# Weight loads in long rows, a fused first down projection, a later state stage, and one comparison moved from VectorE to GpSimd

**Profiler page.** How to read it: one execution, slowest core, us unless ns; L and a number is a source line. 1 busy time by engine, 2 the same in 40 slices (tenths; PEclk the granted TensorE clock), 3 DMA queues, 4 the chain that set the end, 5 groups by cost and what they waited for, 6 DMA issues and landing times.

```text
span 2075.6 us, 34868 instructions; the slowest of 8 cores (2058.2 to 2075.6 us)
## 1 busy us (share of the span) xinstructions
PE 1916.7 (92%) x11554; PEld 1130.0 (54%) x11554; DVE 1215.2 (59%) x1881; ACT 685.4 (33%) x1534; POOL 474.7 (23%) x915
## 2 busy tenths in 40 slices
PE   2559998999999999999999899999999999999998
PEld 1436666656766677666777344444444444444443
DVE  3124545447777777777775466555556565555563
ACT  2113545542222222222221244333344443333342
POOL 3001111113344334443441011111111111111110
PEclk9779999999999999999999999999999999999999
DMA  9995665854354444444341864333333344433322
GB/s 168 133 162 125 192 156 157 198 153 104 114 142 121 125 100 131 136 127 131 105 120 53 221 140 92 92 92 87 81 76 78 91 92 92 92 92 79 77 73 68
DMA packets 311346, 242.11 MB, mean 117 GB/s; under 512 B 238848, under 2 KB 260352, under 8 KB 311040
## 3 DMA queue, kind: packets, MB, share of 16 engines
q1 hardware_dynamic: 266816, 146.83, 29.6%
q0 software_dynamic: 25920, 59.49, 13.6%
q10 hardware_dynamic: 18432, 33.56, 6.1%
HBM read 149.36 MB, written 50.33 MB: 96 GB/s over the span
## 4 chain that ended last, share of the span: by engine, by line
PE 62%; DMA 16%; DVE 7%; issue 5%; POOL 5%; ACT 2%; another core or an unknown queue 2%; SPq 1%; ACTq 0%; DVEq 0%; POOLq 0%
PE psO L781 21%; PE psG L766 16%; PE psG L700 14%; PE psBU L766 5%; PE psO L715 4%; DMA UT<-R 4%; DMA TQ<-f2T 2%; DMA TQ<-f1T 2%; DMA w3sb<-w3T 2%; DMA f1h<-TO 2%; PE psBU L668 2%; PE psO L680 1%; DMA xqh<-R 1%; DVE SM L805 1%
## 5 line engine op out<-in xcount | busy, mean ns | idle before, releaser
L781 PE MATMUL psO<-f2q,HQT 128*128 128x512 fp8e4 x2048 | 448.9, 380 | 2.3 <-DMA HQT<-HQ 2.3
L700 PE MATMUL psG<-ZT,w1sb 128*128 128x256 bf16 (+1 forms) x2816 | 373.5, 277 | 48.0 <-DMA w3sb<-w3T 30.3
L700 PE MATMUL psG<-ZT,w3sb 128*128 128x256 bf16 (+1 forms) x2816 | 369.2, 275 | 0.0
L766 PE MATMUL psG<-f1q,XQT 128*128 128x512 fp8e4 x1536 | 347.6, 383 | 11.5 <-DVE PRE L1009 9.7
L715 PE MATMUL psO<-w2sb,GV 128*128 128x512 bf16 (+1 forms) x1408 | 321.5, 382 | 20.7 <-DMA w2sb<-w2T 20.7
L781 PEld LDWEIGHTS psO<-f2q,HQT 128*128 128x128 bf16 x2048 | 200.5, 98 | 245.7 <-issue 5.1
L700 PEld LDWEIGHTS psG<-ZT,w1sb 128*128 128x128 bf16 (+1 forms) x2816 | 275.5, 99 | 100.7 <-issue 59.7
L641 ACT ACTIVATE H<-PRE 128x512 f16<-128x512 f32 x256 | 161.0, 629 | 475.7 <-DVE PRE L1009 474.1
L700 PEld LDWEIGHTS psG<-ZT,w3sb 128*128 128x128 bf16 (+1 forms) x2816 | 278.6, 99 | 33.8
L571 ACT ACTIVATE GS<-psG 128x256 bf16<-128x256 f32 x352 | 133.8, 381 | 490.0 <-PE psG L700 484.2
L868 DVE TENSOR_TENSOR GV<-GS,psG 128x256 bf16<-128x256 bf16 x352 | 146.1, 417 | 224.4 <-ACT GS L571 223.0
(11 more groups left out here) (86 smaller groups left out, 1454.8 us busy)
## 6 DMA issues: line engine op xcount, KB each, us to landing
X<-x SPq DMA_DIRECT2D x32, 512.0 KB, 4.5
TQ<-f1T ACTq DMA_DIRECT2D x64, 256.0 KB, 4.1
xoh<-X SPq DMA_DIRECT2D x32, 512.0 KB, 4.1
TQ<-f2T ACTq DMA_DIRECT2D x64, 256.0 KB, 4.3
TQ<-f1T POOLq DMA_DIRECT2D x64, 256.0 KB, 3.9
TQ<-f2T POOLq DMA_DIRECT2D x64, 256.0 KB, 3.7
XO<-xoh SPq DMA_DIRECT2D x32, 512.0 KB, 3.6
out<-XO SPq DMA_DIRECT2D x32, 512.0 KB, 3.2
```

What stands on the lines that cost most here:

```text
L700: mm = e.matmul(psG[n % 3][0:fsz, k * TT:(k + 1) * TT], w[:, c, off:off + fsz], ZT[:, c, :], start=(c == 0), stop=(c == NC - 1))
L766: mm = e.matmul(PS6[n % 4][:], XQT[i % 3][:, c, :], f1q[:, c, g * 512:(g + 1) * 512], start=(c == 0), stop=(c == NC - 1))
L781: mm = e.matmul(psO[i % 2][:, h * 512:(h + 1) * 512], HQT[i % 2][:, fc, :], f2q[:, fc, h * 512:(h + 1) * 512], start=(fc == 0), stop=(fc = ...
```

**Old kernel.**

| | before |
|---|---|
| median of 3 runs | 2078.96 us (2075.62 to 2208.32) |
| profiled execution, its own time | 2077.1 us |
| its span, slowest core (2) | 2075.6 us; all cores 2058.2 to 2075.6 us |
| busy: TensorE, VectorE, ScalarE, GpSimd | 1916.7, 1215.2, 685.4, 474.7 us |
| 20 to 40 us: TensorE busy; share of the 16 DMA engines; GB/s | 9.17 us; 1.08; 168 |
| 100 to 120 us | 10.71 us; 1.35; 136 |
| 140 to 165 us | 7.43 us; 0.91; 135 |
| 165 to 200 us | 35.00 us; 0.49; 133 |

**Reference program.**

```
x = x + attn(layernorm(x)):
    u    = rmsnorm(x)*w;  Bu = u @ B_w.T            # 1024 -> 256
    h_t  = sigmoid(log_lambda)*h_(t-1) + Bu_t       # scan over the rows
    x    = x + h @ C_w.T + D_skip*u
    z    = rmsnorm(x)*w
    x    = x + (silu(z @ w1.T) * (z @ w3.T)) @ w2.T # 1024 -> 2736 -> 1024
x = x + ffn(layernorm(x)):
    bitlinear(x, w) = act_quant(rmsnorm(x)) @ weight_quant(w).T + b
    x    = bitlinear(gelu(bitlinear(x, w1)), w2)    # 1024 -> 4096 -> 1024
weight_quant(w): scale = 1/mean|w|; clip(round(w*scale), -1, 1)/scale
```

**Change tried.**

- The host lays w1 and w3 out so that a group's weights of one partition are one row, w1 and w3 together, and the groups become six instead of four; w2 likewise in four groups instead of two. Group 0 holds 2 steps, not 6, and no longer waits for the load of `bwT`.
- The down projection of tile 0 goes through the steps once and serves both halves of the rows in each (`down_0`), waiting for a group of w2 as it comes to it. The other tiles keep `down`.
- The state stage of the next tile comes one step later: `bu` after step 15, `y` after 18 and 19, and what follows on ScalarE, VectorE and GpSimd with it.
- The upper comparison of each ternary piece is made by GpSimd (`above`), one piece ahead and into a bf16 tile, where VectorE made it into an fp8 tile. There is still one tile TM.
- At the end of a tile, the statistics of the second half's output come after the first multiply of the next tile on VectorE instead of before it (`stats_out`).
- At the turn to the second stage, the first transposed load of its input and the loads of the biases are issued ahead of the loads of f1q instead of behind them.

```diff
-GROUPS = [(0, 6), (6, 12), (12, 18), (18, 22)]
+GROUPS = [(0, 2), (2, 5), (5, 9), (9, 13), (13, 17), (17, 22)]
+GROUP2 = [(0, 6), (6, 12), (12, 17), (17, 22)]
 # sync_prog, last tile
                 q.wait_ge(d_ts[1], 16 * (NPC // 2))
+                turn_xq(0)
+                e.dma_start(out=B1T[:], in_=brow(b1d, F2)).then_inc(d_b, 16)
+                e.dma_start(out=B2T[:], in_=brow(b2d, D)).then_inc(d_b, 16)
                 for g in range(8):
                     e.dma_start(out=f1q[:, :, g * 512:(g + 1) * 512],
 # pool_prog
         def group(g):
-            for w, wT in ((w1sb, w1T), (w3sb, w3T)):
-                e.dma_start(out=w[:, :, c0:c1], in_=rearr(wT)[:, :, c0:c1]).then_inc(d_wg[g], 16)
+            e.dma_start(out=w13[:, group_base(g):group_base(g) + n],
+                        in_=w13T[g]).then_inc(d_wg[g], 16)
+        def above(i):
+            q.wait_ge(v_th, 5)
+            q.wait_ge(d_tw[i % NTQ], 16 * (i // NTQ + 1))
+            e.tensor_scalar(out=TM[:], in0=TQ[i % NTQ][:], scalar1=TH[:, 0, wi:wi + 1],
+                            scalar2=1.0, op0=ALU.is_gt, op1=ALU.mult).then_inc(g_tm, 1)
                     store_2(i)
+                    if i + 1 < NPC:
+                        above(i + 1)
                     if i + NTQ < NPC:
                         load_2(i + NTQ)
-        for h in range(2):
-            e.dma_start(out=w2sb[:, 11 * h:11 * (h + 1), :],
-                        in_=rearr(w2T)[:, 11 * h:11 * (h + 1), :]).then_inc(d_w2[h], 16)
+        for h, (f0, f1) in enumerate(GROUP2):
+            e.dma_start(out=w2sb[:, f0:f1, :].rearrange("p c n -> p (c n)"),
+                        in_=w2T[h]).then_inc(d_w2[h], 16)
 # pe_prog
+        def down_0():
+            for fs in range(NF):
+                for h, (f0, f1) in enumerate(GROUP2):
+                    if fs == f0:
+                        q.wait_ge(d_w2[h], 16)
+                q.wait_ge(v_gv, fs + 1)
+                for b in range(2):
+                    for h in range(2):
+                        mm = e.matmul(psO[b][:, h * 512:(h + 1) * 512],
+                                      GV[0:fsz, fs, b * 128:(b + 1) * 128],
+                                      w2sb[0:fsz, fs, h * 512:(h + 1) * 512],
+                                      start=(fs == 0), stop=(fs == NF - 1))
-                if not last and fs == 14:
+                if not last and fs == 15:
                     bu(t + 1)
-                if not last and fs in (17, 18):
-                    y(t + 1, fs - 17)
+                if not last and fs in (18, 19):
+                    y(t + 1, fs - 18)
 # dve_prog, tern
-                    e.tensor_scalar(out=TM[:], in0=w[:], scalar1=TH[:, 0, wi:wi + 1], scalar2=None,
-                                    op0=ALU.is_gt, saturate=False).then_inc(v_tm, 1)
-                    q.wait_ge(v_tm, i + 1)
+                    q.wait_ge(g_tm, i + 1)
```

More of the change, by code:

```diff
@@ L32, with group_of, group_cols, group_base @@
 NTQ = 4
+def group_of(fs):
+    return [g for g, (f0, f1) in enumerate(GROUPS) if f0 <= fs < f1][0]
+def group_cols(g):
+    return sum(FSL[fs][1] for fs in range(*GROUPS[g]))
+def group_base(g):
+    return sum(2 * NC * group_cols(k) for k in range(g))
 class Waits:
@@ L60, in build @@
     cwT = dram("cwT", [NST, D], F32, "ExternalInput").ap()
-    w1T = dram("w1T", [D, F1], F32, "ExternalInput").ap()
-    w3T = dram("w3T", [D, F1], F32, "ExternalInput").ap()
-    w2T = dram("w2T", [NF * 128, D], F32, "ExternalInput").ap()
+    w13T = [dram("w13T%d" % g, [128, 2 * NC * group_cols(g)], F32, "ExternalInput").ap()
+            for g in range(len(GROUPS))]
+    w2T = [dram("w2T%d" % h, [128, (f1 - f0) * D], F32, "ExternalInput").ap()
+           for h, (f0, f1) in enumerate(GROUP2)]
     dsk = dram("dsk", [1, D], F32, "ExternalInput")
@@ L96, in build @@
     s1 = contextlib.ExitStack()
-    w1sb = sbA(s1, "w1sb", [128, NC, F1], BF16)
-    w3sb = sbA(s1, "w3sb", [128, NC, F1], BF16)
+    w13 = sbA(s1, "w13", [128, 2 * NC * F1], BF16)
     ZT = sbA(s1, "ZT", [128, NC, TT], BF16)
@@ L113, in build @@
     TQ = [sbA(s1, "TQ%d" % i, [128, 512], F32) for i in range(NTQ)]
-    TM = sbA(s1, "TM", [128, 512], FP8)
+    TM = sbA(s1, "TM", [128, 512], BF16)
     TO = [sbA(s1, "TO%d" % i, [128, 512], FP8) for i in range(2)]
-    SUMS = sbA(s1, "SUMS", [128, NPC], F32)
     SM = sbA(s1, "SM", [128, 112], F32)
@@ L133, in build @@
     ONES = TQ[0]
-    IDB = TM[:].bitcast(BF16)[:, 0:128]
+    SUMS = TO[0][:].bitcast(F32)
+    IDB = TM[:, 0:128]
     s1.close()
@@ L171, in build @@
     d_cw = sem("d_cw")
-    d_wg = [sem("d_wg%d" % g) for g in range(4)]
-    d_w2 = [sem("d_w2%d" % h) for h in range(2)]
+    d_wg = [sem("d_wg%d" % g) for g in range(len(GROUPS))]
+    d_w2 = [sem("d_w2%d" % h) for h in range(len(GROUP2))]
     d_x = [sem("d_x%d" % s) for s in range(4)]
@@ L195, in build @@
     v_q = sem("v_q")
-    v_tm = sem("v_tm")
+    g_tm = sem("g_tm")
     v_tn = sem("v_tn")
@@ L226, in build @@
     P2_FIRST = min(P2)
-    TERN = (2, 6, 9, 14, 16, 17)
+    TERN = (2, 6, 9, 14, 15, 17)
     def piece(ap, i):
@@ L255, in store_xq, with turn_xq @@
             e.dma_start(out=rows(xqh, 2 * t + b), in_=R[b][:]).then_inc(d_xq[b], 16)
+        def turn_xq(i):
+            q.wait_ge(d_xq[i % 2], 16 * (i // 2 + 1))
+            if i >= 3:
+                q.wait_ge(p_m6, 8 * (i - 2))
+            e.dma_start_transpose(out=XQT[i % 3][:], in_=rows(xqh, i)).then_inc(d_xqt[i % 3], 16)
         def turn_u(t, b):
@@ L266, in turn_z @@
                                   in_=R[b][:]).then_inc(d_zt, 16)
-        load_x(0, 0)
+        for b in range(2):
+            load_x(0, b)
         for dst, src in ((SNWC[:], snwc), (LLS[:], ll)):
             e.dma_start(out=dst, in_=src).then_inc(d_small, 16)
-        load_x(0, 1)
         e.dma_start(out=X[:, 2:4, :], in_=rearr(bwT)).then_inc(d_bw, 16)
@@ L298, in sync_prog @@
                     turn_z(t + 1, b)
[L300 to L304, removed]
         def load_xo(i):
@@ L320, in store_out @@
             e.dma_start(out=rows(out, i), in_=XO[i % 3][:]).then_inc(d_out[i % 3], 16)
[L322 to L325, removed]
+        turn_xq(1)
         for b in range(2):
@@ L354, in group @@
         def group(g):
-            f0, f1 = GROUPS[g]
-            c0, c1 = f0 * 128, min(f1 * 128, F1)
-            for w, wT in ((w1sb, w1T), (w3sb, w3T)):
-                e.dma_start(out=w[:, :, c0:c1], in_=rearr(wT)[:, :, c0:c1]).then_inc(d_wg[g], 16)
+            n = 2 * NC * group_cols(g)
+            e.dma_start(out=w13[:, group_base(g):group_base(g) + n],
+                        in_=w13T[g]).then_inc(d_wg[g], 16)
         def stats_a(t, b):
@@ L425, in load_2 @@
                 d_tw[i % NTQ], 16)
+        def above(i):
+            q.wait_ge(v_th, 5)
+            q.wait_ge(d_tw[i % NTQ], 16 * (i // NTQ + 1))
+            wi = PIECES[i][0]
+            e.tensor_scalar(out=TM[:], in0=TQ[i % NTQ][:], scalar1=TH[:, 0, wi:wi + 1],
+                            scalar2=1.0, op0=ALU.is_gt, op1=ALU.mult).then_inc(g_tm, 1)
         def store_2(i):
@@ L431, in pool_prog @@
         e.memset(NEGH[:], -0.5).then_inc(g_set, 1)
-        e.memset(SUMS[:], 0.0).then_inc(g_set, 1)
+        e.memset(SUMS, 0.0).then_inc(g_set, 1)
         e.memset(NEG1[:], -1.0).then_inc(g_set, 1)
@@ L436, in pool_prog @@
             q.wait_ge(d_x[b], 16)
-        q.wait_ge(d_bw, 16)
+        group(0)
         e.dma_start(out=cwsb[:], in_=rearr(cwT)).then_inc(d_cw, 16)
-        group(0)
-        group(1)
         for b in range(2):
             stats_a(0, b)
-        group(2)
-        group(3)
+        for g in range(1, 4):
+            group(g)
         for b in range(2):
             stats_z(0, b)
-        for h in range(2):
-            e.dma_start(out=w2sb[:, 11 * h:11 * (h + 1), :],
-                        in_=rearr(w2T)[:, 11 * h:11 * (h + 1), :]).then_inc(d_w2[h], 16)
+        for g in range(4, len(GROUPS)):
+            group(g)
+        for h, (f0, f1) in enumerate(GROUP2):
+            e.dma_start(out=w2sb[:, f0:f1, :].rearrange("p c n -> p (c n)"),
+                        in_=w2T[h]).then_inc(d_w2[h], 16)
         def pieces(t, n):
@@ L474, in pool_prog @@
                     stats_a(t + 1, 1)
-                if not last and fs == 19:
+                if not last and fs == 20:
                     stats_z(t + 1, 0)
@@ L486, in pool_prog @@
                     load_2(i)
+                above(0)
         scale_e(NT - 1, 0)
@@ L613, in act_prog @@
                 silu(t, fs)
-                if fs not in (2, 8, 11, 16, 19, 21):
+                if fs not in (2, 8, 11, 17, 20, 21):
                     abs_pieces(t, 1)
@@ L621, in act_prog @@
                     u(t + 1, 1)
-                if not last and fs == 16:
+                if not last and fs == 17:
                     hs(t + 1)
-                if not last and fs == 19:
+                if not last and fs == 20:
                     square(t + 1, 0)
@@ L687, in gate_val @@
```

(75 more changed lines are left out.)

**Effect.** The kernel now needs 4.0% more time.

The changed kernel takes 2153.2 us (median of 4 runs, 2150.17 to 2155.6) against 2077.29 us before: a ratio of 1.0397, 95% interval 1.0356 to 1.0438, so 4% slower. The profiled execution took 2154.26 us; the span of its slowest core (7) is 2152.7 us.

A forecast was written before the change was run, and what follows sets the result against it. TensorE was taken to bound the kernel, busy 1916.7 of 2075.6 us, except at the start, where it waits for weights. Savings of 22 + 17 + 5 + 1 = 45 us gave 2034 us, range 2006 to 2062.

The forecast's parts named there:

- The step that failed: Ternary tiles: comparison moved off VectorE, given 1 us; longer turns at a tile's end hidden by three psG buffers.
- The strongest way to the other side: Tile ends: GpSimd's comparison takes several us, VectorE queues in seven pieces; ten tiles lose 8 us each, 2114 us; slower 0.05.
- the gain of 45 us: Whole kernel: the sum of the forecast savings, 22 + 17 + 5 + 1 us.
- The start, 22 us forecast: Start, where TensorE waits for weights: one-pass down projection about 14 us, last weight about 8 us sooner, together 22.
- the down projection in one pass: First down projection: after the last w2 group about 20 matmuls, 5 us, remain instead of 77, 18.8 us; saves about 14.
- The 8 us for longer rows: Weight loads at the start: longer rows may bring the last weight about 8 us sooner, an estimate without a row.
- The later state stage, 17 us forecast: State product after the start: 14 waits for UT, 24.7 us; one step later, 2.1 us, covers most; about 17 saved.
- The earlier bias loads, 5 us forecast: At the turn, TensorE waits 9.7 us behind PRE; earlier bias loads save about 5, f1q loads giving some back.

**Why the prediction was wrong.**

Forecast were 2034 us and faster; measured were 2153.2 us, 4% slower.

- **The main cause of the outcome is the comparison moved to GpSimd.** With it alone put back on VectorE the kernel took 2048.0 us, 1.0% less than the one before; moved alone into the kernel before, it made that one 4.9% slower. For the same 128x512 piece it takes 2062 ns on GpSimd and 483 ns on VectorE.
- **The step that failed** is the one that gave this move 1 us of gain, because three psG buffers (the PSUM buffers of the gate step) would hide a longer turn at the tile's end. It put no number on the operation, for which the trace before had no row of its size, and so did not add up the turn: VectorE's second comparison, a store issue, GpSimd's comparison and the handovers are 4.1 us a piece, where VectorE alone took 1.5. With seven pieces at a tile's end, VectorE's last add started at 748.8 us, 13.6 us after the end of the down projection in the tile looked at; the three buffers hid 5.4 us and TensorE idled 9.87.
- **Length and turn.** Halving the columns shortened the operation to 1236 ns, a tile from 75.6 to 71.1 us and the kernel to 2116.4 us, so the operation's length costs. A straight line through the two lengths, an estimate, leaves about 35 of the 105 us between the changed kernel and the one with the comparison back on VectorE to the turn itself. The comparison was meant to run one piece ahead; with one tile TM and the store in front of it in GpSimd's order it never did. A second TM was not tried, so the runs show what the move cost as it was built here, not that it must cost this.
- **The strongest way to the other side named just this**: a comparison of several us, seven pieces in a row, ten tiles, some 8 us each, 2114 us. It was right in mechanism; it had a chance of 0.05. A tile lost about 10.6 us (75.6 against 65.1), and the gain of 45 us set against it was 22.
- **The sum of the ten tiles** (5 to 14): 749.2 us against 642.6 with the comparison on VectorE, 107 us. TensorE's wait for the gate step's buffers grew by 74 us (16.3 to 90.5 over the whole span). The clock is the other part: granted 0.93 on average from 520 to 1040 us, between the levels of 2.4 and 1.2 GHz (1.00 with the comparison on VectorE), and a gate matmul took 283 ns instead of 273, which at 352 a tile is an estimated 35 us.
- The Trainium skill (GPSIMD Engine Reference, 4.1 Engine selection) advises VectorE for elementwise work on a tile, and has such work with one input run at roughly line rate on GpSimd. This trace does not agree with the second: 2062 against 483 ns, 4.3 times as long, and the measurement decides. The operation on GpSimd also multiplies by 1.0 and writes bf16, and no run shows what part of the time that is.
- **The start, 22 us forecast, gave 12**: with the comparison on VectorE tile 0 ended at 166.3 us, before at 178.7. Of the forecast, 14 us were for the down projection in one pass, which needs w2 only as it goes; that held: with the weights in their old layout its last 20 matmuls took 4.6 us after the last wait for w2, where 77 had taken 18.8. The 8 us for longer rows, an estimate without a row, gave nothing, for want of a wait: in the changed kernel the weights came sooner (168 GB/s in 60 to 125 us against 135), but the transposes of tile 1's state input (UT) landed after 52.6 us instead of 19.9, and TensorE, which has the state product in its order between two gate steps, stood 40 us. With the old layout, and the rest kept, they landed after 17.9 us and tile 0 ended at 166.2, the same. That run also had w1 and w3 in the old four groups, so length and grouping of the rows are not told apart.
- The Trainium skill (DMA: Bandwidth & Descriptors, Queues, rings and completion order) has each engine take turns between queues by whole packets. The trace fits that so far as the transposes were held up where the same bytes came in 1856 packets in place of 11584; no run shows the turns themselves.
- **The later state stage, 17 us forecast, gave 14**: after the start TensorE's waits for UT were 24.7 us before and 10.4 with the comparison on VectorE.
- **The earlier bias loads, 5 us forecast, gave nothing that shows**: at the turn to the second stage, the wait for the first layer's result with its bias (PRE) fell from 9.7 to 5.9 us, but that for the second product's transposed input (HQT) grew from 2.3 to 9.6, and from the last tile's end to the end it is 909.4 against 908.8 us.
- So the rest of the change was forecast at 44 us and is worth 22 (2070.0 to 2048.0), or 1.0%. Neither the moved statistics nor the two small moves that the list of the change does not name (the first input loaded ahead of the small vectors, one ternary piece from after step 16 to after step 15) were run by themselves.

**What to carry to other kernels.**

Before an operation moves to another engine, its time there has to be known for that shape, and then the whole turn of the handover (both operations, the issues between them, the waits) multiplied by how many stand in a row in front of what the bounding engine needs. A relief of an engine that the bounding one hardly waits for has little to win: here VectorE was given 0.48 us a piece and then waited 3.4 for the next. An operation issued one piece ahead is not ahead where it shares one buffer with its reader. A faster bulk load is worth only what the next wait lets through: look for small transfers that share its engines.

**What the runs showed of the hardware.**

- GpSimd's comparison with a per-partition scalar, with a multiply by 1.0, f32 to bf16, took 2062 ns for 128x512 and 1236 ns for 128x256: 3.2 ns a column and 0.41 us fixed, by these two sizes.
- VectorE did not get slower beside it: its second comparison took 748 ns against 753, the adds of 128x1024 1213 against 1214. GpSimd's took 2.00 us in the loop above, while VectorE stood idle. So contention between the two is not what cost here.
- With casting loads of the same bytes in rows of 16 KB and more instead of 3 and 4 KB, all DMA went at 168 instead of 135 GB/s in 60 to 125 us, and the small transposes beside them took 2.6 times as long to land (52.6 against 19.9 us).
- TensorE's granted clock stood at 0.50 from 750 to 754 us, after an idle stretch of 9.87 us, and at 1.00 again from 756 us; over the ternary tiles, with such a stretch in each, a gate matmul took 283 ns instead of 273.
